# A gather split over three queues: 13 rows a chunk on SyncE, 10 on ScalarE, one edge transfer, and a candidate layout with the layer innermost

**Trace summary.** One profiled execution on the slowest core, in us unless ns is written; L12 is line 12 of the kernel. 1 busy time (PEld: TensorE's weight loads), 2 busy tenths in 40 slices (PEclk: granted clock), 3 DMA queues, 4 the chain that ended last, 5 costly groups with the idle time before them and its releaser, 6 DMA issues.

```text
span 1607.2 us, 43251 instructions
## 1 busy us (share of the span) xinstructions
PE 1481.6 (92%) x11345; PEld 1421.9 (88%) x11345; DVE 1329.9 (83%) x2117; ACT 262.4 (16%) x473; POOL 1129.6 (70%) x1204
## 2 busy tenths in 40 slices
PE   5999999998998989898989989898998989899987
PEld 5899999998898989898989989797998989898986
DVE  6799999997887879797888878687986987798875
ACT  4221111111111111111111111111111111111112
POOL 6777777777777777777767767676776676767722
PEclk9999999999999999999999999999999999999999
DMA  8333333333333333333333333333333333333321
GB/s 193 84 74 79 72 81 74 78 76 79 74 76 78 76 76 75 76 77 77 70 78 68 83 71 76 73 68 77 68 86 67 70 79 68 78 72 78 76 48 42
DMA packets 176401, 123.43 MB, mean 77 GB/s; under 512 B 107131, under 2 KB 156210, under 8 KB 176152
## 3 DMA queue, kind: packets, MB, share of 16 engines
q0 software_dynamic: 37856, 38.82, 14.1%
q1 hardware_dynamic: 105766, 56.86, 13.7%
q10 hardware_dynamic: 32530, 24.94, 6.4%
HBM read 117.10 MB, written 3.40 MB: 75 GB/s over the span
## 4 chain that ended last, share of the span: by engine, by line
SPq 56%; PE 20%; issue 18%; POOL 2%; DMA 2%; DVE 1%; ACTq 1%; ACT 0%; DVEq 0%; POOLq 0%
SPq L401 38%; PE p_pick L1045 13%; SPq L397 9%; SPq L362 4%; SPq L361 3%; POOL gathered L434 2%; PE p_messages L1026 2%; PE p_edges_T L1008 2%; PE p_messages L1053 2%; DMA edges<-in_edge_attr_dram 1%; ACTq L584 0%; PE p_bc L1060 0%; DMA src_first<-in_src_dram 0%; DVE total L891 0%; DVE Y L888 0%
## 5 line engine op out<-in xcount | busy, mean ns | idle before, releaser
L434 POOL DMA_INDIRECT gathered<-Y_rows,src_all x1140 | 1076.0, 944 | 402.1 <-issue 326.2
L1045 PE MATMUL p_pick<-Y_parts,onehot_src 128*128 128x384 f32 (+1 forms) x5520 | 1052.1, 349 | 0.0
L1045 PEld LDWEIGHTS p_pick<-Y_parts,onehot_src 128*128 128x128 f32 x5520 | 986.3, 193 | 10.8
L815 DVE TENSOR_TENSOR onehot_src<-src_spread,p_dve 128x1024 fp32r<-128x1024 int32 x345 | 405.8, 1214 | 0.0
L775 DVE TENSOR_TENSOR masked<-p_pick,layer_mask 128x448 f32<-128x448 f32 x345 | 213.7, 621 | 206.2 <-PE p_pick L1045 205.4
L784 DVE TENSOR_REDUCE gathered<-masked 128x64 f32<-128x448 f32 x345 | 309.1, 933 | 0.0
L553 ACT COPY edges_T<-p_edges_T 128x512 f32<-128x512 f32 x196 | 114.8, 586 | 1109.7 <-PE p_edges_T L1008 812.4
L1008 PE MATMUL p_edges_T<-ident,edges 128*128 128x128 f32 x782 | 133.3, 295 | 96.3 <-DMA edges<-in_edge_attr_dram 93.0
L1026 PE MATMUL p_messages<-w_edges,edges_T 128*128 128x128 f32 x1564 | 208.1, 276 | 2.1 <-ACT edges_T L553 2.1
L1026 PEld LDWEIGHTS p_messages<-w_edges,edges_T 128*128 128x128 f32 x1564 | 203.0, 192 | 3.5 <-issue 2.6
L1008 PEld LDWEIGHTS p_edges_T<-ident,edges 128*128 128x128 f32 x782 | 84.9, 144 | 114.8 <-DMA edges<-in_edge_attr_dram 100.1
(11 more groups left out here) (128 smaller groups left out, 201.9 us busy)
## 6 DMA issues: line engine op xcount, KB each, us to landing
row_tile<-Y_rows SPq DMA_DIRECT2D x2560, 0.2 KB
edges<-in_edge_attr_dram SPq DMA_DIRECT2D x190, 192.0 KB
slow_tile<-Y_rows ACTq DMA_DIRECT2D x1920, 0.2 KB
src_spread<-codes ACTq DMA_DIRECT2D x155, 128.0 KB
gathered<-Y_rows,src_all POOLq DMA_INDIRECT x1140
edges<-in_edge_attr_dram SPq DMA_DIRECT2D x191, 64.0 KB
src_spread<-codes ACTq DMA_DIRECT2D x35, 64.0 KB
Y_rows<-Y SPq DMA_DIRECT2D x6, 256.0 KB
```

Of the source, the lines that this page charges most:

```text
L434: nc.gpsimd.indirect_dma_start(out=gathered[c % G][0:parts, j * D:(j + 1) * D], out_offset=None, in_=table, in_offset=bass.IndirectOffsetO ...
L815: nc.vector.tensor_tensor(onehot_src[k % SRC_SLOTS][:, :, :], sources.unsqueeze(1).to_broadcast([P, CLASSES, P]), p_class_node.unsqueeze(2 ...
L1045: last = nc.tensor.matmul(p_pick[k % 2][:, 0:blocks * D], onehot_src[k % SRC_SLOTS][:, r, :], Y_parts[:, part, r:NW:CLASSES, :], start=(r ...
```

**Timings so far.**

| what | value |
|---|---|
| time, median of 3 | 1611.86 us (1610.83 to 1612.99) |
| the profiled execution's own time | 1610.21 us |
| its span | 1607.2 us |
| mean granted TensorE clock | 0.971 of full speed |
| TensorE busy | 1481.6 us (92%) |
| VectorE busy | 1329.9 us (83%) |
| GpSimd busy | 1129.6 us (70%) |
| ScalarE busy | 262.4 us (16%), DMA issues not counted |
| TensorE matmuls idle until the edges' DMA landed | 93.0 us in 43 waits |
| GpSimd idle until VectorE had added the rows | 77.7 us in 72 waits |
| chain of waits, share of the span | SyncE's queue 56% (row DMAs 38%, register loads 9%, edge loads 7%), TensorE 20% |

**Task.**

```python
features = H[id_Xe[0]]                       # H = x, id_Xe = (src, dst)
M_in = jnp.concatenate([features, Xe], axis=1)
Y = jax.nn.relu(M_in @ M_W.T + M_b)          # a message for each edge
Z = jax.ops.segment_sum(Y, id_Xe[1], num_segments=H.shape[0])
U_in = jnp.concatenate([H, Z], axis=1)
H_next = jax.nn.relu(U_in @ U_W.T + U_b)
x = _layernorm(x + H_next, axis=-1)
```

**Change tried.** SyncE's tile comes every tenth chunk and is sent in steps of 13 rows instead of 16; ScalarE's comes every 14th in steps of 10 instead of 12. Together they serve 31 tiles instead of 35, and TensorE picks 349 tiles instead of 345; GpSimd gathers as many as before. All 8 tiles of a chunk now interleave, so that the edge values are one transfer of 256 KB (2 KB a partition) instead of two (192 and 64 KB), and the sources of a tile are every eighth of the chunk. The masked candidates are stored with the layer innermost: the multiply now reads PSUM with a stride, and the sum reads SBUF without one.

```diff
-    CODED = TILES - RT
+    CODED = 2
+    UNCODED = TILES - CODED
     ROWS_TILE = TILES - 2
-    ROWS_EVERY = 9
-    ROWS_AT_ONCE = 16
-    row_chunks = list(range(2 * ROWS_EVERY + 1, NC, ROWS_EVERY))
+    ROWS_EVERY = 10
+    ROWS_AT_ONCE = 13
+    row_chunks = list(range(2 * ROWS_EVERY, NC, ROWS_EVERY))
...
-    SLOW_EVERY = 12
-    SLOW_AT_ONCE = 12
+    SLOW_EVERY = 14
+    SLOW_AT_ONCE = 10
     SLOW_STEPS = -(-P // SLOW_AT_ONCE)
-    slow_chunks = list(range(2 * SLOW_EVERY + 2, NC, SLOW_EVERY))
+    slow_chunks = list(range(2 * SLOW_EVERY - 5, NC, SLOW_EVERY))
...
-        masked = [sb(f"masked{u}", [P, LAYERS, D]) for u in range(2)]
+        masked = [sb(f"masked{u}", [P, D, LAYERS]) for u in range(2)]
...
-                if c < X:
-                    sp.dma_start(edges[u][:, :], edge_whole[c]).then_inc(s_edges_loaded[u], 16)
-                elif c < NC:
-                    sp.dma_start(edges[u][:, 0:RT * D], edge_runs[c]).then_inc(s_edges_loaded[u], 16)
-                    sp.dma_start(edges[u][:, RT * D:TILES * D].rearrange("p (t d) -> p t d", d=D),
-                                 edge_ones[c]).then_inc(s_edges_loaded[u], 16)
+                if c < NC:
+                    sp.dma_start(edges[u][:, :], edge_runs[c]).then_inc(s_edges_loaded[u], 16)
...
             sp.dma_start(row_sources[:, :],
-                         chunk_rows(src)[row_chunks[0]:NC:ROWS_EVERY, ROWS_TILE * P:(ROWS_TILE + 1) * P]
-                         ).then_inc(s_row_sources_loaded, 16)
+                         chunk_rows(src)[row_chunks[0]:NC:ROWS_EVERY, ROWS_TILE:CHUNK:TILES],
+                         allow_slow_non_contiguous=True).then_inc(s_row_sources_loaded, 16)
...
                 nc.vector.tensor_tensor(masked[k % 2][:, :, :],
-                                        p_pick[k % 2][:, 0:LAYERS * D].rearrange("p (b d) -> p b d", d=D),
-                                        layer_mask[c % 2][:, t, :].unsqueeze(2).to_broadcast([P, LAYERS, D]),
+                                        p_pick[k % 2][:, 0:LAYERS * D].rearrange("p (b d) -> p d b", d=D),
+                                        layer_mask[c % 2][:, t, :].unsqueeze(1).to_broadcast([P, D, LAYERS]),
                                         ALU.mult).then_inc(s_masked, 1)
...
                 nc.vector.tensor_reduce(gathered[c % G][:, j * D:(j + 1) * D],
-                                        masked[k % 2][:, :, :].rearrange("p b d -> p d b"), AX.X, ALU.add
+                                        masked[k % 2][:, :, :], AX.X, ALU.add
                                         ).then_inc(s_pick_summed, 1)
...
-                    ends = floats[h0][0:n, j:RUN:RT] if j < RT else floats[h0][0:n, j * P:(j + 1) * P]
-                    last = nc.tensor.transpose(p_index[batch % 2][:, (j - t) * n:(j - t + 1) * n], ends,
-                                               ident[0:n, 0:n])
+                    last = nc.tensor.transpose(p_index[batch % 2][:, (j - t) * n:(j - t + 1) * n],
+                                               floats[h0][0:n, j:CHUNK:TILES], ident[0:n, 0:n])
```

More of the change, by code:

```diff
@@ L50, in gnn_residual_layernorm_kernel @@
     X = 5
-    RT = 6
-    RUN = RT * P
     G = 6
@@ L110, in loaded_by @@
     def loaded_by(c):
[L111 to L116, removed]
+        return sum(16 if d < NC else 32 for d in range(c % EDGE_SLOTS, c + 1, EDGE_SLOTS))
+    edge_runs = edge_attr[0:NC * CHUNK, :].rearrange("(c p j) d -> c p (j d)", p=P, j=TILES)
     def first_chunks(edge_values):
@@ L384, in _ @@
             sp.dma_start(slow_sources[:, :],
-                         chunk_rows(src)[slow_chunks[0]:NC:SLOW_EVERY, ROWS_TILE * P:(ROWS_TILE + 1) * P]
-                         ).then_inc(s_slow_sources_loaded, 16)
+                         chunk_rows(src)[slow_chunks[0]:NC:SLOW_EVERY, ROWS_TILE:CHUNK:TILES],
+                         allow_slow_non_contiguous=True).then_inc(s_slow_sources_loaded, 16)
             sp.dma_start(row_sources[:, :],
-                         chunk_rows(src)[row_chunks[0]:NC:ROWS_EVERY, ROWS_TILE * P:(ROWS_TILE + 1) * P]
-                         ).then_inc(s_row_sources_loaded, 16)
+                         chunk_rows(src)[row_chunks[0]:NC:ROWS_EVERY, ROWS_TILE:CHUNK:TILES],
+                         allow_slow_non_contiguous=True).then_inc(s_row_sources_loaded, 16)
             def load_rows(t, r0):
@@ L495, in spread_src @@
             def spread_src(c):
-                q, k0 = c - X, (picked_tiles(c)[0] - RT) * P
+                q, k0 = c - X, (picked_tiles(c)[0] - UNCODED) * P
                 if q >= SPREADS:
@@ L680, in _ @@
                 dve.wait_ge(s_src_rows_loaded[h0], 16 * (1 + (n % 16 > 0)))
-                nc.vector.tensor_scalar(src_codes[h0][0:n, :], src_rows[h0][0:n, RUN:CHUNK], CLASS_NODES - 1, None,
-                                        ALU.bitwise_and).then_inc(s_codes, 1)
+                nc.vector.tensor_scalar(src_codes[h0][0:n, :].rearrange("c (j p) -> c j p", j=CODED),
+                                        src_rows[h0][0:n, :].rearrange("c (p j) -> c j p", j=TILES)[:, UNCODED:TILES, :],
+                                        CLASS_NODES - 1, None, ALU.bitwise_and).then_inc(s_codes, 1)
             copy_odd_index(1, src_all)
@@ L743, in _ @@
             dve.wait_ge(s_index_even, 2)
-            link(nc.vector.tensor_scalar(src_layer[:, :, :], src_all[:, :, RT:TILES], CLASS_NODES.bit_length() - 1,
+            link(nc.vector.tensor_scalar(src_layer[:, :, :], src_all[:, :, UNCODED:TILES], CLASS_NODES.bit_length() - 1,
                                          None, ALU.logical_shift_right))
@@ L813, in compare_src @@
                     dve.wait_ge(s_picked, k - SRC_SLOTS + 1)
-                sources = src_spread[q % SPREADS][:, (j - RT) * P:(j - RT + 1) * P]
+                sources = src_spread[q % SPREADS][:, (j - UNCODED) * P:(j - UNCODED + 1) * P]
                 nc.vector.tensor_tensor(onehot_src[k % SRC_SLOTS][:, :, :],
```

**After the run.** Run time went up by 1.5%.

| what | before | after |
|---|---|---|
| time, median | 1612.4 us (1610.83 to 1612.99) | 1636.77 us (1634.42 to 1637.63) |
| ratio to before | | 1.015, 95% interval 1.0133 to 1.0168 |
| the profiled execution's span | 1607.2 us | 1634.4 us |
| mean granted TensorE clock | 0.971 | 0.975 |
| TensorE, VectorE busy | 1481.6, 1329.9 us | 1491.2, 1230.4 us |

A forecast was written before the change was run, and what follows sets the result against it. SyncE's queue was taken to bound the steady part: the 159 chunks after 300 us go from 8.0 to about 7.45 us, 87 us less, so 1612 - 87 gives 1525, stated as 1527 us, range 1506 to 1560.

The forecast's parts named there:

- The step that failed: On SyncE's queue: three rows (1.2 us), one transfer (0.45 us) and some register loads fewer take a step from 8.8 to 7.1 us.
- SyncE's queue bounds the kernel before: In the steady part, eight chunks in nine with 16 rows (8.8 us) and one with edge loads alone make about 8.0 us a chunk.
- The price of a row: On SyncE's queue: 16 rows take 6.48 us of a chunk's 8.8, about 0.41 us each.
- A transfer: On SyncE's queue: sending a chunk's edges with one transfer fewer saves 0.45 us a step.
- TensorE's gaps: On TensorE: part of the slower clock (0.97) comes back with the gaps, beside the 87 us less.
- GpSimd end about level with the other queues: GpSimd's gathers stay at one per 1.24 us, 7.5 us a chunk, but start up to six chunks ahead, so end about level.
- judged rightly as off the path: On VectorE: neither the sum's nor the multiply's change ends a wait, at 83% busy.
- The sum fell to 608 ns as forecast: On VectorE: the sum should fall from 933 ns towards 0.6 us, as contiguous sums of 512 elements took 686 ns.
- the multiply did not rise: On VectorE: the multiply may rise from 621 ns by as much as the sum falls.
- the forecast's route to slower: On VectorE: strided PSUM read makes the multiply 0.9 us longer, sum stays 933 ns, near 1660 us; slower overall had chance 0.04.

**Why the prediction was wrong.**

The prediction was 1527 us, in a range of 1506 to 1560, with 4 chances in 100 for slower; the change gave 1636.77 us.

**The step that failed** is the sentence that the change takes "three rows (1.2 us), one transfer (0.45 us) and some register loads off each step: 8.8 becomes 7.1, now in every chunk"; 8.8 us is what one chunk's edge transfers, register load and row DMAs held SyncE's queue before. The load that brings row numbers from SBUF into SyncE's registers was taken as something that shrinks with the count. It did not: 16 numbers took 1.18 us before, 13 took 2.9 us in seven of ten steps, and even the two well placed loads of 13 took 1.19 us, no less than 16. Steps of 13 put the start of a load at 11, 24, 37, 50 and so on, and only a start at a multiple of four numbers (16 bytes) was fast. The added 1.7 us undid the 1.2 us of three rows and the 0.5 us of a transfer, and since rows now go in every chunk, where one in nine had none, SyncE's queue came to 8.26 us a chunk from 8.08. Over the whole kernel SyncE's register loads took 434 us where they had taken 189; of these 245 us more, 256 row DMAs fewer gave back about 105 and the missing transfers about 100, by the prices measured here, which leaves some 40 us (an estimate) where the kernel lost 24.

**The main cause of the measured outcome** is therefore the start of the register loads. With only the loads widened to multiples of four, rows and transfers as changed, the kernel took 1515.6 us, 121 us less. With only SyncE's loads aligned it took 1516.3 us. With the table of the kernel before shifted by four bytes, nothing else, it took 1978.0 us instead of 1612, as 160 loads of 3.49 us in place of 1.18 us ask for. The trace of the kernel before could not show it: every load in it started at a multiple of 16 numbers on SyncE and of 12 on ScalarE, so its 1.18 us said nothing of a load from 11 or 37.

The lengths fit a load that from an aligned start takes four numbers at a time and what is left over singly, and from any other start takes all of them singly, each fetch about 0.2 us: from an aligned start 8, 12 and 16 numbers took 0.73, 0.96 and 1.18 us (2, 3 and 4 fetches), 10 and 13 took 1.17 and 1.19 (4 fetches each), 11 took 1.36 (5 fetches); off it 10, 13 and 16 took 2.38, 2.90 and 3.49 us. Starts at 20, 60 and 76 were fast, so 16 bytes are enough, and every start off them was slow, whether by one, two or three numbers. That the hardware works in such groups is read off these lengths and not shown by itself. The Trainium skill, "Runtime: NRT & Kernel Launch", section "Instruction fetch mechanics", puts a load of registers at about 200 ns a register even in bulk; the page tells of loads from HBM, and these are from SBUF. By that figure, as an estimate, 13 numbers are 2.6 us and 16 are 3.2. The unaligned loads come near it (0.22 us a number in both); the aligned ones do not, at 1.18 us for 16, and there the measurement decides.

**What was right.** The forecast said that SyncE's queue bounds the kernel before, at about 8.0 us a chunk: it measured 8.08, and 2.3 us more in each of its 160 loads came out in the time almost whole. The price of a row (0.41 us) held. A transfer was worth 0.54 to 0.58 us and not 0.45, a mis-sized term of the right sign: putting the second transfer back cost 102 us. Once the loads are aligned a step takes 7.0 us where 7.1 was forecast, the kernel 1515.6 us against 1527, and with TensorE's gaps gone its mean granted clock rose to 0.995 from 0.975.

How a stall costs clock is seen in the changed kernel at 823.5 us. After 4.0 us without work for TensorE its transposes and picks ran at half the clock (1.2 of 2.4 GHz), and two picks took 8.31 us where 5.91 were usual; by 834 us it had the full clock. The stretches, in us from the span's start; then their length, the busy us (and instructions) of TensorE's matmuls, its weight loads, VectorE, ScalarE and GpSimd, the granted clock, the DMA share and GB/s:

```profile
823.50:824.70 1.20, 1.16 (x5) 1.16 (x6) 1.20 (x3) 0.00 (x0) 0.92 (x1) 0.50 0.14 28
824.70:829.00 4.30, 4.30 (x14) 4.21 (x14) 1.19 (x2) 0.00 (x0) 3.36 (x4) 0.50 0.24 53
834.00:840.00 6.00, 6.00 (x41) 5.87 (x38) 5.18 (x10) 1.19 (x2) 2.83 (x3) 1.00 0.29 80
```

**What was half right.** The forecast had GpSimd end about level with the other queues. By the trace it ends last as soon as SyncE's queue does not: with aligned loads its gathers run for 1422 us, one per 1.25 us with 0.30 us between two, while TensorE, busy 97%, is close behind. No run made GpSimd's work lighter, so that it is the bound is read from the trace and not shown by a change. It fits that 13 rows a step with aligned loads (1515.6 us) and the old 16 rows a step with the single transfer (1515.4 us) end the same: both queues come to about 7.5 us a chunk or less, and GpSimd needs 7.5. With the single transfer in place, the change to 13 rows was not needed.

**VectorE** was judged rightly as off the path. The sum fell to 608 ns as forecast, the multiply did not rise (622 ns), so the forecast's route to slower (a multiply 0.9 us longer and a sum no faster, 1660 us) did not happen. With loads aligned, the old layout of the candidates and the new one took 1515.7 and 1515.6 us.

**What to carry to other kernels.**

When a step size of a table changes, write down where each step starts, and compare loads by their start and not by their length alone: four bytes of shift were worth 366 us here. A queue that issues DMAs in order is costed by everything in it, register loads included, and a row of the trace that shows an aligned load prices only aligned loads. Where two or three queues lie within half a microsecond a chunk, find the next bound before trimming the first one further: a cut that goes below that bound gains nothing.

**What the runs showed of the hardware.**

- A register load of 16 numbers from SBUF took 1.18 us from a 16-byte boundary and 3.49 us four bytes past one; 13 took 1.19 and 2.90 us. A load widened to the boundaries on both sides was faster than the exact one by 1.7 us.
- VectorE's multiply of 128x448 from PSUM took 622 ns with a step of 256 bytes and 621 ns without; its sum of the same size from SBUF took 933 to 948 ns with that step and 608 without. The Trainium skill, "SBUF — State Buffer", section "Door 1: The DMA port swizzle", says that SBUF is read in lines of 16 bytes and that each access that crosses to a new line pays a penalty; the sum agrees. Its like remark on PSUM is about matmuls, and no run here shows one with such a step; VectorE's multiply paid nothing for it.
- A second edge transfer on SyncE's queue cost more than its own issue of 0.42 us: 0.54 us in a step, and 0.58 us a chunk over 170 chunks.
